# First two pairs of a three-layer feature-crossing kernel: rotations and the first replicated output made by TensorE from 0/1 matrices

## The chip, the cores and the metric

One NeuronCore of a Trainium2 chip runs the whole program. The metric is the device time of one execution in microseconds (us); the time given for a kernel is the median over its runs. Five engines work side by side and meet only at semaphores: TensorE (PE, matrix products into PSUM), VectorE (DVE), ScalarE (ACT), GpSimd (POOL) and SyncE (SP, which here only issues DMAs and waits).

## The reference

The input `x0` has 2048 rows of 32 features with 16 values each. Three layers follow, each with a weight W of shape 32 x H x 64 (H is 32 in the first layer, 64 in the other two):

```python
x0 = embeddings            # (2048, 32, 16)
xk = x0
for W in (W0, W1, W2):
    xk = relu(einsum('bmd,bhd,mhk->bkd', x0, xk, W))
    outs.append(sum(xk, axis=2))
return concatenate(outs, axis=1)     # (2048, 192)
```

For each row b and each position d, every product `x0[m] * xk[h]` is formed and all of them are summed with the weight `W[m, h, k]`. So a layer is a matrix product whose contraction runs over all pairs (m, h); its right side has to be made first, by elementwise products. All of it is in float32.

## The kernel before

**Tiling.** The 2048 x 16 columns (b, d) are cut into 32 "pairs" of 1024 columns; a pair is two blocks of 512. For a layer, the pairs (m, h) are cut into "units" of 128 partitions. A unit is one elementwise product of two tiles of 128 x 1024: a rotated copy of x0, `x0rot[:, slot, a, :]`, whose partition 32q + r holds feature (r + 4a + q) mod 32, and `xk` replicated four times over the partitions. Eight rotations a = 0..7 cover all m. In layer 0 the products x0[m] x0[h] are symmetric, so five units do (a = 0..4, weights `w0 + w0t`); layers 1 and 2 have 64 outputs, so two halves (s = 0, 1) and 16 units each. On PE one unit is two matmuls, one per block, whose outputs take 64 columns each and lie in different halves of `acc`; float32 makes two MATMUL instructions of each.

**Who does what.** SP copies x from DRAM twice, one copy below the other, into a scratch tensor `x0_twice` (`make_twice`), so that any rotation is one window of 32 rows. From it SP loads the rotations into `x0rot` (`load_group`, line 200; three slots, one pair each) in five groups, `LOADS = [(0, 1), (2, 3), (4,), (5,), (6, 7)]`. Each group has four DMAs, one for every q, and one semaphore `x_landed[slot][group]`. The plain replicated x0 comes by `load_rep` (line 193) into `x0rep`. ACT puts the second factor in place: in layer 0 it copies `x0rep` to PSUM (`xk0`, line 487); in layers 1 and 2 it takes the relu of the accumulator (line 430) and copies its two halves of 32 rows four times: `half1` in SBUF (for POOL), `xk0` in PSUM and `xk1` in PSUM (lines 445 and 474). DVE forms the products of layer 0 and ten units of each later stage, two units an instruction (line 376, buffers `zv`, three deep); POOL forms the other six (line 314, `zp`). PE multiplies them (line 571). DVE also sums over d (line 342).

**Order.** Two pairs make a period of six stages, `STAGES`. The first period has five of them: stage 0 (layer 0, pair 0), stage 2 (layer 0, pair 1), stage 3 (layer 1, pair 0), stage 4 (layer 1, pair 1), stage 5 (layer 2, pair 0). Every engine's program is written out by hand in this order, and every engine runs its own program strictly in order. PE's order inside a stage of layer 1 or 2 is `PE_ORDER`: first the first DVE chunk ("v", 0), then the first POOL chunk ("g", 0), and so on. After the first period the same code runs in a loop, three periods a turn.

**The order of the loads at the start** (SP, lines 219 to 235). Pair 0's groups 0 to 2, half of each issued by SP and half by ACT; x0rep of pair 1; the weights w1; pair 1's groups 0 to 2; then groups 3 and 4 of pair 0 and of pair 1; then the copies and loads for pair 2. Nothing but the end of the two copies holds this queue, and most of it is issued long before it lands.

Of the kernel before, what the change touches and what calls it, by code (L numbers as in the profile page):

```python
# [20 lines left out]
B, M, D, K = 2048, 32, 16, 64  # L21
Q = 4
# [5 lines left out]
A0 = 5  # L28
# [19 lines left out]

PE_ORDER = [("v", 0), ("g", 0), ("v", 1), ("v", 2), ("g", 1), ("v", 3), ("v", 4), ("g", 2)]
PE_ORDER0 = [("v", 0), ("v", 1), ("v", 2)]  # L50


class When:
# [73 lines left out]
def build(nc, xt, w0, w0t, w1, w2, out):  # L127
# [7 lines left out]
    with ctx:  # L135
        def sb(name, shape):
            return ctx.enter_context(nc.sbuf_tensor(name, shape, f32))
# [18 lines left out]
        w_sb = {1: sb("w1_sb", [128, A, 2, K]), 2: sb("w2_sb", [128, A, 2, K])}  # L156
        sums = sb("sums", [128, RING, 3, BB])
        rows = sb("rows", [128, RING, 3, BB])

        xk0 = [ps(f"xk0_{i}", [128, PAIRW]) for i in range(2)]  # L160
        xk1 = ps("xk1", [128, PAIRW])
# [16 lines left out]
        act_summed = [sem(f"act_summed{i}") for i in range(2)]  # L178
        rows_turned, rows_free = sem("rows_turned"), sem("rows_free")
        out_stored, end_stored = sem("out_stored"), sem("end_stored")  # L180


        by_row = out.rearrange("(blk pair b) (l s k) -> blk s b pair l k", blk=2, b=BB, l=3, s=2)
# [22 lines left out]
        def _(sp):  # L206
# [88 lines left out]
        @block.gpsimd  # L295
        def _(pool):
            nc.gpsimd.memset(w0_sb[:, 4, :], 0.0).then_inc(w0_zeroed, 1)  # L297
            nc.gpsimd.memset(w0t_sb[:], 0.0).then_inc(w0_zeroed, 1)  # L298

            def stage(w, k):  # L300
# [31 lines left out]
        def _(dve):  # L332
# [23 lines left out]
            def stage(w, k):  # L356
# [6 lines left out]
                for c, (s, a) in enumerate(chunks):  # L363
# [2 lines left out]
                        dve.wait_ge(xk0_ready[half_of(w, k)], w.n(per, c0 + 1))  # L366
                    if s == 1:
                        dve.wait_ge(xk1_ready, w.n(4, big_ord(k) + 1))
                    if layer < 2:
                        for g, n in loads_of(w, range(a, a + na), times):  # L370
                            dve.wait_ge(x_landed[slot][g], n)
# [8 lines left out]
                    if c == 0:  # L380
                        if k >= 2 and not (w.tc == 0 and k == 3):
                            sum_over_d(w, k - 2)
                        elif k < 2 and w.tc > 0 and not (w.tc == NPERIOD):
                            sum_over_d(When(w.tc - 1, w.u), k + 4)

            def period(w):
                for k in range(6):
                    if not (w.tc == 0 and k == 1):
                        stage(w, k)
                if w.tc > 0:  # L390
                    turn_period(w)

            period(When(0))
# [16 lines left out]
        def _(act):  # L410
# [67 lines left out]
            def fill_x0(w, k):  # L478

                e = STAGES[k][1]  # L480
                per, c = set_ord(w, k)
                act.wait_ge(rep_landed[e], w.n(16 * Q, 16 * Q))
                if w.u is not None or 3 * w.tc + c > 0:
                    kb, back = user_before(w, k)
                    act.wait_ge(zv_ready, vec_made(w.back(back), kb, half0_chunks(kb)))
                for blk in range(2):
                    last = nc.scalar.copy(xk0[k % 2][:, BLK * blk:BLK * blk + BLK],  # L487
                                          x0rep[:, e, BLK * blk:BLK * blk + BLK])
                last.then_inc(xk0_ready[k % 2], 1)

            def period(w):
                first = w.tc == 0
                before = When(w.tc - 1, w.u)
                if not first:
                    fill_half1(w, 1)
                fill_x0(w, 0)
                if not first:
                    fill_xk0(w, 1)
                    relu(before, 5)
                    fill_xk1(w, 1)  # L500
                if first:
                    fill_x0(w, 2)
                relu(w, 0)
                if not first:
                    fill_x0(w, 2)
                if first:
                    fill_xk0(w, 3)
                fill_half1(w, 3)
                if not first:
                    fill_xk0(w, 3)  # L510
                fill_xk1(w, 3)
                if not first:
                    relu(w, 1)
# [17 lines left out]
            for g in range(3):  # L531
                load_group(act, 0, 0, g, range(2, Q))
            period(When(0))
# [14 lines left out]
        def _(pe):  # L548
# [25 lines left out]

            def period(w):
                for k in range(6):
                    if not (w.tc == 0 and k == 1):
                        if w.tc == 0 and k == 3:
                            pe.wait_ge(w12_landed[1], 16)
                        if w.tc == 0 and k == 5:  # L580
                            pe.wait_ge(w12_landed[2], 16)
                        stage(w, k)

            pe.wait_ge(w0_summed, 1)
            period(When(0))
# [29 lines left out]
```

## Time and profile before

| what | value |
|---|---|
| median of 3 runs | 1056.58 us (1055.75 to 1057.59) |
| the profiled execution | 1056.36 us |
| span of its instructions | 1054.5 us |
| PE busy | 1023.5 us (97%) |
| DVE, POOL, ACT busy | 948.3, 872.4, 775.9 us |
| PE waiting for products of DVE | 26.2 us |
| DMA, mean over the span | 155 GB/s |

The span runs from the first to the last instruction of the profiled execution. PE is busy for nearly all of it; the rest of its time lies at the start. An engine's "busy" counts only its own work, and the idle time before an instruction is put down to what ended it. DMA engines are shared by all queues: their share of busy time in a stretch says whether transfers wait for each other.

### The profile page before, as it was taken

The page shows a single profiled execution, that of the slowest core. Times are in us where ns is not written, and L with a number is a line of the kernel's source. Part 1 is how long each engine was busy: PE and PEld are TensorE (multiplying, and loading weights), DVE is VectorE, ACT ScalarE, POOL GpSimd, SP SyncE. Part 2 cuts the span into 40 slices and gives each one's busy share as a digit, 9 for nine tenths or more (in the row PEclk, how much of TensorE's full clock was granted, in tenths as well). Part 3 has the DMA queues.
Part 4 walks back from the last instruction along what each step waited for, and adds up shares of the span by engine and source line. Part 5 has one row for each costly group of instructions (what it writes and reads, how often), then busy time and mean ns, then how long its engine had stood idle before and what let it go on. Part 6 is the DMA issues. An engine that isn't in the chain of part 4 may idle for free.

```text
span 1054.5 us, 16347 instructions
## 1 busy us (share of the span) xinstructions
PE 1023.5 (97%) x4736; PEld 340.5 (32%) x4736; DVE 948.3 (90%) x531; ACT 775.9 (74%) x1313; POOL 872.4 (83%) x198
## 2 busy tenths in 40 slices
PE   2799999999999999999999999999999999999998
PEld 0243333333333333333333333333333333333332
DVE  2889899898999999899998998989899898998986
ACT  2786878776787776877878786777877778777782
POOL 0798978969889797878969788797888898789695
PEclk9899999999999999999999999999999999999999
DMA  9979479393874839659286782938859196692500
GB/s 238 250 186 233 111 172 212 73 227 84 201 183 107 196 92 234 139 130 235 69 189 148 178 205 66 232 89 194 191 118 237 39 228 147 151 223 59 126 1 8
DMA packets 67459, 163.51 MB, mean 155 GB/s; under 512 B 27936, under 2 KB 28192, under 8 KB 67360
## 3 DMA queue, kind: packets, MB, share of 16 engines
q1 hardware_dynamic: 66304, 160.49, 65.9%
q10 hardware_dynamic: 1056, 1.84, 0.6%
q8 instruction: 45, 0.74, 0.3%
q14 instruction: 54, 0.44, 0.1%
HBM read 160.69 MB, written 9.96 MB: 162 GB/s over the span
## 4 chain that ended last, share of the span: by engine, by line
PE 89%; issue 3%; DVE 2%; ACT 2%; DMA 2%; SPq 1%; ACTq 0%; DVEq 0%
PE acc L571 89%; DVE zv L376 2%; DMA x0rot<-x_twice 2%; ACT half L445 1%; SPq L200 1%; ACT xk L487 0%; DVE sums L342 0%; DMA x_twice<-xt 0%; SPq L193 0%; ACT act_sb L430 0%; DVEq L374 0%; SPq L213 0%; SPq L226 0%; ACTq L534 0%; DVE rows L348 0%
## 5 line engine op out<-in xcount | busy, mean ns | idle before, releaser
L314 POOL TENSOR_TENSOR zp<-x0rot,half 128x2048 f32<-128x2048 f32 x192 | 871.8, 4571 | 169.8 <-ACT half L445 168.6
L376 DVE TENSOR_TENSOR zv<-x0rot,xk 128x2048 f32<-128x2048 f32 (+1 forms) x416 | 894.0, 2199 | 91.0 <-ACT xk L445 58.3
L571 PE MATMUL acc<-zv,w_sb 128*64 128x512 f32 x3200 | 726.0, 596 | 27.0 <-DVE zv L376 26.2
L571 PEld LDWEIGHTS acc<-zv,w_sb 128*64 128x64 f32 x3200 | 229.1, 137 | 490.9 <-issue 427.2
L571 PE MATMUL acc<-zp,w_sb 128*64 128x512 f32 x1536 | 362.4, 592 | 0.0
L445 ACT COPY xk<-act_sb 32x512 f32<-32x512 f32 x512 | 297.3, 581 | 63.4 <-DVE zv L376 57.2
L445 ACT COPY half<-act_sb 32x512 f32<-32x512 f32 x512 | 315.5, 616 | 18.6 <-issue 11.4
L430 ACT ACTIVATE act_sb<-acc 128x512 f32<-128x512 f32 x96 | 57.3, 597 | 172.7 <-PE acc L571 172.2
L571 PEld LDWEIGHTS acc<-zp,w_sb 128*64 128x64 f32 x1536 | 111.4, 137 | 218.3 <-issue 216.0
L474 ACT COPY xk<-half 128x512 f32<-128x512 f32 x128 | 70.9, 586 | 1.6
L342 DVE TENSOR_REDUCE sums<-act_sb 128x32 f32<-128x512 f32 x96 | 65.1, 678 | 5.2 <-ACT act_sb L430 5.2
L487 ACT COPY xk<-x0rep 128x512 f32<-128x512 f32 x64 | 35.4, 588 | 9.6 <-DMA x0rep<-xt 9.2
L487 ACT ACT_TABLE_LOAD x1 | 1.3, 1283 | 9.3 <-issue 9.3
L334 DVE TENSOR_TENSOR w_sb<-w_sb,w0t_sb 128x320 f32<-128x320 f32 x1 | 0.5, 493 | 7.5 <-DMA w0t_sb<-w0t 7.5
L348 DVE STREAM_TRANSPOSE rows<-sums 128x192 f32<-128x192 f32 (+2 forms) x18 | 6.2, 348 | 0.1
L297 POOL MEMSET w_sb<- 128x64 f32 x1 | 0.2, 151 | 0.3 <-POOLq L609 0.3
L298 POOL MEMSET w0t_sb<- 128x320 f32 x1 | 0.4, 364 | 0.0
L609 POOL MEMSET const-float32-0.0<- 128x1 f32 x1 | 0.1, 98 | 0.2 <-issue 0.2
L609 POOL MEMSET const-bfloat16-1.0<- 128x1 bf16 x1 | 0.1, 102 | 0.0
L609 POOL MEMSET const-uint8-127<- 128x1 uint8 x1 | 0.1, 102 | 0.0
L609 POOL MEMSET const-float32-1.0<- 128x1 f32 x1 | 0.1, 98 | 0.0
## 6 DMA issues: line engine op xcount, KB each, us to landing
x0rot<-x_twice SPq DMA_DIRECT2D x380, 256.0 KB, 7.8
x0rot<-x_twice SPq DMA_DIRECT2D x254, 128.0 KB, 8.4
x0rep<-xt SPq DMA_DIRECT2D x126, 128.0 KB, 3.0
x_twice<-xt SPq DMA_DIRECT2D x64, 128.0 KB, 10.2
out<-rows SPq DMA_DIRECT2D x124, 12.0 KB, 6.6
x0rot<-x_twice ACTq DMA_DIRECT2D x4, 256.0 KB, 6.9
w_sb<-w SPq DMA_DIRECT2D x2, 512.0 KB, 17.1
x0rep<-xt ACTq DMA_DIRECT2D x2, 128.0 KB, 2.8
```

The lines of the kernel that those rows point to most:

```text
L200: eng.dma_start(x0rot[M * q:M * q + M, slot, a0:a0 + na, :], src).then_inc(x_landed[slot][g], 16)
L298: nc.gpsimd.memset(w0t_sb[:], 0.0).then_inc(w0_zeroed, 1)
L314: i = nc.gpsimd.tensor_tensor(zp[:, zi], x0rot[:, slot, CH * c:CH * c + CH, :], half1[:, o % 2, :].unsqueeze(1).to_broadcast([128, CH, PAI ...
L334: nc.vector.tensor_tensor(w0_sb[:], w0_sb[:], w0t_sb[:], ALU.add).then_inc(w0_summed, 1)
L342: nc.vector.tensor_reduce(sums[:, (2 * w.tc + dp) % RING, layer, :], act_sb[:, h, :].rearrange("p (b d) -> p b d", d=D), axis=AX.X, op=ALU ...
L348: nc.vector.transpose(rows[:, at, layers, :], sums[:, at, layers, :]).then_inc(rows_turned, 1)
L376: i = nc.vector.tensor_tensor(zv[:, z % NZV, 0:na], x0rot[:, slot, a:a + na, :], xk[:, :].unsqueeze(1).to_broadcast([128, na, PAIRW]), ALU ...
L430: nc.scalar.activation(act_sb[:, h, :], acc[h][:, :], ACT.Relu).then_inc(act_ready[h], 1)
L445: last = nc.scalar.copy(dst[32 * q:32 * q + 32, BLK * blk:BLK * blk + BLK], act_sb[row:row + 32, parity, :])
L474: last = nc.scalar.copy(xk1[:, BLK * blk:BLK * blk + BLK], half1[:, o % 2, BLK * blk:BLK * blk + BLK])
L487: last = nc.scalar.copy(xk0[k % 2][:, BLK * blk:BLK * blk + BLK], x0rep[:, e, BLK * blk:BLK * blk + BLK])
L571: last = nc.tensor.matmul(acc[half_of(w, k)][K * blk:K * blk + K, :], lhsT, z[:, i, BLK * blk:BLK * blk + BLK], start=first, stop=end)
```

## The change

- Layer 0 of the first two pairs no longer takes rotations 0 to 3 from `x0rot`. PE makes each of them from `x0rep` with a 0/1 matrix (`turn`, 32 rows by 128 columns, one matmul for each block), in one of the PSUM buffers `xk0[0]`, `xk0[1]`, `xk1`. DVE multiplies that with `x0rep` in SBUF, one unit an instruction (`first_unit`). Rotation 4 is still read from `x0rot`.
- The replicated output of layer 0, pair 0, is made by PE with another 0/1 matrix (`spread_half`), in `xk0[1]` and `xk1`; ACT copies `xk1` to `half1`. For pair 1 and all later stages ACT makes the copies as before.
- POOL makes the 0/1 matrices at the start, with two memsets and seven selections.
- SP loads in another order: x0rep of pair 1 early; of pair 0 group 2 first, then 0, w1, 1, 3, 4; then all groups of pair 1, from 0 to 4. ACT's share of pair 0's loads has the same new order.
- The rest of the first period (stages 3 to 5) and the loop are as they were.

Core of the diff:

```diff
@@ SP
             make_twice(0)
             load_rep(sp, 0, 0, range(2))
+            load_rep(sp, 1, 1)
             make_twice(1)
             wait_twice(0)
-            for g in range(3):
+            for g in (2, 0):
                 load_group(sp, 0, 0, g, range(2))
-            load_rep(sp, 1, 1)
             sp.dma_start(w_sb[1][:], w1).then_inc(w12_landed[1], 16)
+            load_group(sp, 0, 0, 1, range(2))
+            for g in (3, 4):
+                load_group(sp, 0, 0, g)
             wait_twice(1)
-            for g in range(3):
+            for g in range(len(LOADS)):
                 load_group(sp, 1, 1, g)
-            for p in range(2):
-                for g in range(3, len(LOADS)):
-                    load_group(sp, p, p, g)
...
@@ POOL
+            nc.gpsimd.memset(pick[:], 0.0).then_inc(pick_made, 1)
+            for i, base in enumerate((-32, 0, 32)):
+                pool.wait_ge(pick_made, i + 1)
+                nc.gpsimd.affine_select(out=pick[:], in_=pick[:], compare_op=ALU.not_equal, fill=1.0, base=base,
+                                        pattern=[[-Q, TURNS], [-1, Q], [-1, M]], channel_multiplier=1).then_inc(pick_made, 1)
...
@@ DVE
+            def first_unit(p, a):
+                z = 3 * p + a // 2
+                dve.wait_ge(rep_landed[p], 16 * Q)
+                if a < TURNS:
+                    dve.wait_ge(turned, TURNS * p + a + 1)
+                    x = turn_buf[TURN_BUF[TURNS * p + a]][:, :]
+                else:
+                    dve.wait_ge(x_landed[p][2], 16 * Q)
+                    x = x0rot[:, p, a, :]
...
+                i = nc.vector.tensor_tensor(zv[:, z % NZV, a % 2, :], x, x0rep[:, p, :], ALU.mult)
...
+            def first_period():
+                w = When(0)
+                for a in range(A0):
+                    first_unit(0, a)
+                first_unit(1, 0)
+                first_unit(1, 1)
+                sum_over_d(w, 0)
+                for a in range(2, A0):
+                    first_unit(1, a)
+                for k in (3, 4, 5):
+                    stage(w, k)
...
@@ ACT
+            def first_period():
+
+                act.wait_ge(zv_ready, len(VEC_CHUNKS0))
+                act.sem_inc(xk0_ready[0], 1)
+                relu(When(0), 0)
+                act.wait_ge(xk1_ready, 1)
+                for blk in range(2):
+                    last = nc.scalar.copy(half1[:, 0, BLK * blk:BLK * blk + BLK], xk1[:, BLK * blk:BLK * blk + BLK])
+                last.then_inc(half1_ready, 1)
+                act.wait_ge(zv_ready, 2 * len(VEC_CHUNKS0))
+                act.sem_inc(xk0_ready[0], 1)
+                rest(When(0))
...
@@ PE
+            def turn(p, a):
...
+                for blk in range(2):
+                    last = nc.tensor.matmul(turn_buf[TURN_BUF[m]][:, BLK * blk:BLK * blk + BLK],
+                                            pick[M * blk:M * blk + M, a, :, :],
+                                            x0rep[M * blk:M * blk + M, p, BLK * blk:BLK * blk + BLK], start=True, stop=True)
+                last.then_inc(turned, 1)
...
+            def spread_half(half, dst, ready):
+                for blk in range(2):
+                    row = K * blk + 32 * half
+                    last = nc.tensor.matmul(dst[:, BLK * blk:BLK * blk + BLK], spread[row:row + 32, :, :],
+                                            act_sb[row:row + 32, 0, :], start=True, stop=True)
+                last.then_inc(ready, 1)
...
+            def first_period():
+                w = When(0)
+                pe.wait_ge(pick_made, 4)
+                for a in range(3):
+                    turn(0, a)
+                pe.wait_ge(w0_summed, 1)
+                unit(0, 0)
+                turn(0, 3)
+                unit(0, 1)
+                unit(0, 2)
+                turn(1, 0)
+                unit(0, 3)
+                unit(0, 4)
+                turn(1, 1)
+                turn(1, 2)
+                pe.wait_ge(spread_made, 5)
+                pe.wait_ge(act_ready[0], 1)
+                unit_made(pe, 1, 0)
+                spread_half(0, xk0[1], xk0_ready[1])
+                unit_made(pe, 1, 1)
+                spread_half(1, xk1, xk1_ready)
+                turn(1, 3)
+                for a in range(A0):
+                    unit(1, a)
+                pe.wait_ge(w12_landed[1], 16)
+                stage(w, 3)
+                stage(w, 4)
...
```

The queue of SP, from the first load of rotations to pair 2's copies, before. `32x2x1024` is a group of two rotations (0, 1 or 4), `32x1024` under L200 one of a single rotation (2 or 3); `x8` is eight DMAs, four for each group.

```order
L200 DMA x0rot<-x0_twice 32x2x1024 [waits twice_made0]
L200 DMA x0rot<-x0_twice 32x2x1024 x3
L200 DMA x0rot<-x0_twice 32x1024 x2
L193 DMA x0rep<-xt 32x1024 x4
L226 DMA w1_sb<-w1 128x1024
L200 DMA x0rot<-x0_twice 32x2x1024 [waits twice_made1]
L200 DMA x0rot<-x0_twice 32x2x1024 x7
L200 DMA x0rot<-x0_twice 32x1024 x8
L200 DMA x0rot<-x0_twice 32x2x1024 x4
L200 DMA x0rot<-x0_twice 32x1024 x4
```

And in the changed kernel:

```order
L208 DMA x0rep<-xt 32x1024 x6
L228 DMA x0_twice<-xt 32x1024 x2
L215 DMA x0rot<-x0_twice 32x1024 [waits twice_made0]
L215 DMA x0rot<-x0_twice 32x1024
L215 DMA x0rot<-x0_twice 32x2x1024 x2
L241 DMA w1_sb<-w1 128x1024
L215 DMA x0rot<-x0_twice 32x1024 x4
L215 DMA x0rot<-x0_twice 32x2x1024 x4
L215 DMA x0rot<-x0_twice 32x2x1024 [waits twice_made1]
L215 DMA x0rot<-x0_twice 32x2x1024 x7
L215 DMA x0rot<-x0_twice 32x1024 x8
```

Before, pair 1's groups 0 and 1 (the first eight after w1) and its group 2 (the first four of the `x8` of single rotations; the other four are pair 0's group 3) stand ahead of pair 0's groups 3 and 4. Now all of pair 0 stands ahead, and pair 1's group 2 follows as the first four of the last row.

The program of DVE, from layer 0 of pair 1 to the first chunks of stage 3, before. In brackets is what the instruction waits for; `x_landed1_2` is slot 1 (pair 1), group 2.

```order
L376 TENSOR_TENSOR zv<-x0rot,xk0_0 128x2048 [waits zv_used,x_landed1_0,xk0_ready0]
L342 TENSOR_REDUCE sums<-act_sb 128x32 [waits act_ready0]
L376 TENSOR_TENSOR zv<-x0rot,xk0_0 128x2048 [waits zv_used,x_landed1_1]
L376 TENSOR_TENSOR zv<-x0rot,xk0_0 128x1024 [waits zv_used,x_landed1_2]
L376 TENSOR_TENSOR zv<-x0rot,xk0_1 128x2048 [waits zv_used,x_landed0_0,xk0_ready1]
```

And in the changed kernel:

```order
L425 TENSOR_TENSOR zv<-xk0_1,x0rep 128x1024 [waits zv_used,turned,rep_landed1]
L425 TENSOR_TENSOR zv<-xk1,x0rep 128x1024 [waits turned,rep_landed1]
L368 TENSOR_REDUCE sums<-act_sb 128x32 [waits act_ready0]
L425 TENSOR_TENSOR zv<-xk0_0,x0rep 128x1024 [waits zv_used,turned,rep_landed1]
L425 TENSOR_TENSOR zv<-xk0_0,x0rep 128x1024 [waits turned,rep_landed1]
L425 TENSOR_TENSOR zv<-x0rot,x0rep 128x1024 [waits zv_used,x_landed1_2,rep_landed1]
L404 TENSOR_TENSOR zv<-x0rot,xk0_1 128x2048 [waits zv_used,x_landed0_0,xk0_ready1]
```

Pair 1's waits for its groups 0 and 1 are gone from this place; the wait for its group 2 stays, in the last instruction ahead of stage 3.

## Rows read from the trace of the kernel before

**Rows 1.** The page: time of PE, and its costliest group with the idle time before it.

```profile
PE 1023.5 (97%) x4736; PEld 340.5 (32%) x4736; DVE 948.3 (90%) x531; ACT 775.9 (74%) x1313; POOL 872.4 (83%) x198
L571 PE MATMUL acc<-zv,w_sb 128*64 128x512 f32 x3200 | 726.0, 596 | 27.0 <-DVE zv L376 26.2
```

**Rows 2.** Busy time in one stretch: length, engines, PE clock, DMA share, GB/s.

```profile
38.06:1050.50 1012.44, 1010.57 (x4696) 337.12 (x4696) 932.57 (x520) 760.00 (x1288) 866.47 (x191) 1.00 0.66 152
```

**Rows 3.** Waits from 0 to 75 us: total us, times, longest.

```profile
PE acc L571 <- DVE zv L376: 25.1, 4, 15.5
DVE zv L376 <- DMA x0rot<-x_twice: 15.7, 4, 8.0
```

**Rows 4.** What L571 on PE waited for after 38.1 us: us, times.

```profile
  DVE zv L376: 1.7, 4
```

**Rows 5.** Timeline of DVE: start, us, instruction, idle before and its releaser.

```profile
32.30 14.41 DVE L376 TENSOR_TENSOR zv<-x0rot,xk 128x2048 f32<-128x2048 f32 x7 [1.32 <-DMA x0rot<-x_twice]
34.50 1.22 DVE L376 TENSOR_TENSOR zv<-x0rot,xk 128x1024 f32<-128x1024 f32 x1
35.63 2.28 DVE L376 TENSOR_TENSOR zv<-x0rot,xk 128x2048 f32<-128x2048 f32 x1
```

**Rows 6.** Timeline of PE and its weight loads (PEld): the starts of bursts, and spacing.

```profile
15.54 6.71 PE L571 MATMUL acc<-zv,w_sb 128*64 128x512 f32 x20 [15.54 <-DVE zv L376]
31.41 0.26 PEld L571 LDWEIGHTS acc<-zv,w_sb 128*64 128x64 f32 x2 [0.58 <-issue]
32.26 0.26 PEld L571 LDWEIGHTS acc<-zv,w_sb 128*64 128x64 f32 x2 [0.59 <-issue]
38.06 1.94 PE L571 MATMUL acc<-zv,w_sb 128*64 128x512 f32 x8 [0.63 <-DVE zv L376]
38.52 0.17 PEld L571 LDWEIGHTS acc<-zv,w_sb 128*64 128x64 f32 x2 [0.26 <-issue]
38.94 0.17 PEld L571 LDWEIGHTS acc<-zv,w_sb 128*64 128x64 f32 x2 [0.26 <-issue]
```

**Rows 7.** DMAs on SP, one by one: issue time, then us to landing.

```profile
L200 SPq DMA_DIRECT2D x0rot<-x_twice x1: 423/423/423, 17.4 to 17.4; - x1
DMA to landing us min/median/max: 16.9/16.9/16.9
...
L200 SPq DMA_DIRECT2D x0rot<-x_twice x1: 427/427/427, 21.2 to 21.2; - x1
DMA to landing us min/median/max: 19.8/19.8/19.8
...
L193 SPq DMA_DIRECT2D x0rep<-xt x2: 421/500/580, 2.3 to 2.9; - x2
DMA to landing us min/median/max: 3.6/3.6/3.6
```

**Rows 8.** The stretches of fastest and slowest transfer, columns as in rows 2.

```profile
9.00:18.00 9.00, 2.46 (x6) 0.85 (x8) 3.59 (x2) 2.39 (x3) 0.00 (x0) 1.00 1.04 295
18.00:27.00 9.00, 4.25 (x16) 0.85 (x12) 2.12 (x2) 5.70 (x10) 0.00 (x0) 0.99 1.04 216
27.00:36.00 9.00, 4.79 (x16) 1.36 (x18) 6.59 (x5) 6.68 (x12) 3.23 (x1) 0.63 1.04 242
36.00:41.00 5.00, 4.37 (x22) 1.53 (x20) 5.00 (x3) 3.44 (x6) 5.00 (x2) 1.00 1.05 243
```

**Rows 9.** Two stretches with their granted clock, columns as in rows 2.

```profile
19.93:22.30 2.37, 2.33 (x12) 0.56 (x8) 0.19 (x1) 1.11 (x2) 0.00 (x0) 1.00 1.06 190
26.76:33.57 6.81, 3.04 (x8) 0.85 (x8) 4.16 (x3) 6.66 (x12) 0.80 (x1) 0.50 1.04 244
```

**Rows 10.** Timeline of ACT: the relu of layer 0, pair 1.

```profile
37.48 0.60 ACT L430 ACTIVATE act_sb<-acc 128x512 f32<-128x512 f32 x1 [3.66 <-PE acc L571]
```

**Rows 11.** POOL: lines of the page.

```profile
L314 POOL TENSOR_TENSOR zp<-x0rot,half 128x2048 f32<-128x2048 f32 x192 | 871.8, 4571 | 169.8 <-ACT half L445 168.6
L298 POOL MEMSET w0t_sb<- 128x320 f32 x1 | 0.4, 364 | 0.0
```

More of the change, by code:

```diff
@@ L158, in build @@
         rows = sb("rows", [128, RING, 3, BB])
+        pick = sb("pick", [2 * M, TURNS, Q, M])
+        spread = sb("spread", [128, Q, 32])
         xk0 = [ps(f"xk0_{i}", [128, PAIRW]) for i in range(2)]
@@ L180, in build, with unit_made @@
         out_stored, end_stored = sem("out_stored"), sem("end_stored")
+        pick_made, spread_made = sem("pick_made"), sem("spread_made")
+        turned, half_made = sem("turned"), sem("half_made")
+        turn_buf = [xk0[0], xk0[1], xk1]
+        def unit_made(eng, p, a):
+            if a % 2 == 0 and a < A0 - 1:
+                eng.wait_ge(half_made, 2 * p + a // 2 + 1)
+            else:
+                eng.wait_ge(zv_ready, 3 * p + a // 2 + 1)
         by_row = out.rearrange("(blk pair b) (l s k) -> blk s b pair l k", blk=2, b=BB, l=3, s=2)
@@ L298, in _ @@
             nc.gpsimd.memset(w0t_sb[:], 0.0).then_inc(w0_zeroed, 1)
+            nc.gpsimd.memset(pick[:], 0.0).then_inc(pick_made, 1)
[3 more added lines that the diff above has]
+                                        pattern=[[-Q, TURNS], [-1, Q], [-1, M]], channel_multiplier=1).then_inc(pick_made, 1)
+            nc.gpsimd.memset(spread[:], 0.0).then_inc(spread_made, 1)
+            for i, base in enumerate((0, -32, -64, -96)):
+                pool.wait_ge(spread_made, i + 1)
+                nc.gpsimd.affine_select(out=spread[:], in_=spread[:], compare_op=ALU.not_equal, fill=1.0, base=base,
+                                        pattern=[[0, Q], [-1, 32]], channel_multiplier=1).then_inc(spread_made, 1)
             def stage(w, k):
@@ L368, in stage @@
                         dve.wait_ge(xk1_ready, w.n(4, big_ord(k) + 1))
+                        if w.tc == 0 and k == 3:
+                            dve.wait_ge(half1_ready, 1)
                     if layer < 2:
@@ L384, in stage @@
                             sum_over_d(When(w.tc - 1, w.u), k + 4)
+            def first_unit(p, a):
[4 more added lines that the diff above has]
+                    x = turn_buf[TURN_BUF[TURNS * p + a]][:, :]
+                else:
+                    dve.wait_ge(x_landed[p][2], 16 * Q)
+                    x = x0rot[:, p, a, :]
+                if a % 2 == 0 and z >= NZV:
+                    dve.wait_ge(zv_used, z + 1 - NZV)
+                i = nc.vector.tensor_tensor(zv[:, z % NZV, a % 2, :], x, x0rep[:, p, :], ALU.mult)
+                i.then_inc(half_made if a % 2 == 0 and a < A0 - 1 else zv_ready, 1)
+            def first_period():
[9 more added lines that the diff above has]
+                    stage(w, k)
             def period(w):
                 for k in range(6):
[L388 to L393, printed above, removed]
+                    stage(w, k)
+                turn_period(w)
+            first_period()
             with dve.Fori(0, TRIPS) as u:
@@ L482, in fill_x0 @@
                 act.wait_ge(rep_landed[e], w.n(16 * Q, 16 * Q))
[L483 to L485 removed]
+                kb, back = user_before(w, k)
+                act.wait_ge(zv_ready, vec_made(w.back(back), kb, half0_chunks(kb)))
                 for blk in range(2):
@@ L491, in period, with rest @@
             def period(w):
-                first = w.tc == 0
                 before = When(w.tc - 1, w.u)
-                if not first:
-                    fill_half1(w, 1)
+                fill_half1(w, 1)
                 fill_x0(w, 0)
[L497 to L502, printed above, removed]
+                fill_xk0(w, 1)
+                relu(before, 5)
+                fill_xk1(w, 1)
                 relu(w, 0)
[L504 to L507, printed above, removed]
+                fill_x0(w, 2)
                 fill_half1(w, 3)
-                if not first:
-                    fill_xk0(w, 3)
+                fill_xk0(w, 3)
                 fill_xk1(w, 3)
-                if not first:
-                    relu(w, 1)
+                relu(w, 1)
+                rest(w)
+            def first_period():
[9 more added lines that the diff above has]
+                rest(When(0))
+            def rest(w):
                 relu(w, 2)
@@ L530, in _ @@
             act.wait_ge(twice_made[0], 32)
-            for g in range(3):
+            for g in (2, 0, 1):
                 load_group(act, 0, 0, g, range(2, Q))
-            period(When(0))
+            first_period()
             with act.Fori(0, TRIPS) as u:
@@ L576, in period @@
                 for k in range(6):
[L577 to L585, printed above, removed]
+                    stage(w, k)
+            def turn(p, a):
+                m = TURNS * p + a
+                pe.wait_ge(rep_landed[p], 16 * Q)
+                users = [n for n in range(m) if TURN_BUF[n] == TURN_BUF[m]]
+                if users:
+                    unit_made(pe, *divmod(users[-1], TURNS))
+                for blk in range(2):
[3 more added lines that the diff above has]
+                last.then_inc(turned, 1)
@@ new lines, in unit @@
+            def unit(p, a):
+                unit_made(pe, p, a)
+                for blk in range(2):
+                    last = nc.tensor.matmul(acc[0][K * blk:K * blk + K, :], w0_sb[:, a, :],
+                                            zv[:, (3 * p + a // 2) % NZV, a % 2, BLK * blk:BLK * blk + BLK],
+                                            start=a == 0, stop=a == A0 - 1)
+                if a % 2 or a == A0 - 1:
+                    last.then_inc(zv_used, 1)
+            def spread_half(half, dst, ready):
+                for blk in range(2):
+                    row = K * blk + 32 * half
+                    last = nc.tensor.matmul(dst[:, BLK * blk:BLK * blk + BLK], spread[row:row + 32, :, :],
+                                            act_sb[row:row + 32, 0, :], start=True, stop=True)
+                last.then_inc(ready, 1)
@@ new lines, in first_period @@
+            def first_period():
[25 more added lines that the diff above has]
+                stage(w, 4)
+                pe.wait_ge(w12_landed[2], 16)
+                stage(w, 5)
```

3 lines of the change are left out of this document (added).

## The prediction

> **What bounds the kernel now.** I read the page first. PE is busy for 97% of the span, and nearly all that it waits is put down to DVE's products, 26.2 us [rows 1]. The table by stretch says where: from 38.06 us on PE is busy for 1010.57 of 1012.44 us [rows 2], and in all that time it waits 1.7 us for DVE [rows 4]. The waits up to 75 us hold the other 25.1 us, four waits, the longest 15.5 us; behind them stands DVE, which waits 15.7 us in four waits for the loads of x0rot [rows 3]. So the time of this kernel is the moment at which PE begins the first stage of layer 1 (stage 3, at 38.06 us), plus a stretch in which PE does not stop. A change of the start is worth what it moves this moment, and nothing behind it gives the shift back.
>
> What sets 38.06? The timeline of DVE: it waits until 32.30 for pair 1's group 1, and then runs seven products in a row [rows 5]. The first is pair 1's units 2 and 3, the second, from 34.50, its unit 4, and the third, from 35.63, the first chunk of stage 3; it ends at 35.63 + 2.28 = 37.91, and PE starts 0.15 us later [rows 5, 6]. The loads are late since there is a backlog: in every stretch from 9 to 41 us the DMA engines are busy throughout (share 1.03 to 1.05, 216 to 295 GB/s) [rows 8]. A DMA issued at 17.4 us, the last of pair 1's group 2, lands 16.9 us later, at 34.3; the one issued at 21.2, the last of pair 0's group 4, lands 19.8 us later, at 41.0 [rows 7]. In this stretch a load lands when the bytes ahead of it have gone through, not when it was issued.
>
> **The change, part by part.**
>
> *Layer 0 made by TensorE.* Its earliest start is the landing of x0rep, 2.9 + 3.6 = 6.5 us [rows 7]; the SP queue is the same up to there. The 0/1 matrices are POOL's. By the nearest rows a memset costs 0.364 / 320 = 1.14 ns a column and a product 4.571 / 2048 = 2.23 ns [rows 11], so a selection over 512 columns is 0.6 to 1.1 us, and the memset and three of them 2.3 to 4.0 us, done by about 5.2 us; I take no delay. PE then has, ahead of pair 1's unit 4, fifteen steps in its own order up to the last turn: eight turns, two spreads, five units. Each is two pairs of instructions of 512 columns. A pair that runs side by side starts 0.85 us after the last at the low clock and 0.43 at the high one (32.26 - 31.41, 38.94 - 38.52 [rows 6]), so a step is 1.7 or 0.86 us. If the clock rises 4.4 us after the burst's start, as it did in the first burst (from 15.54, full clock granted by 19.93 [rows 6, 9]), the steps end at 6.6 + 4.4 + 12.4 x 0.86 = 21.7 us; with some 3 us of hand-overs to DVE and ACT on the way, 25 us. Bounds: if the two blocks of a turn or spread run one after the other, each of the ten costs twice, and the end is at 6.6 + 4.4 + (8.7 x 1.71 + 5 x 0.86) + 3 = 33 us. No row here has a matmul with 32 rows, so both ends stand; I take the low one. What hides either is the wait for x0rot below, with 8 us to spare at the worst of these ends.
>
> The Trainium skill's page "TensorE: Matmul & The Clock Gate" (Part 3: Packing small matmuls) has matmuls on different row groups run concurrently. By it a turn costs 0.86 us warm; this is the low end, and no run here shows it yet.
>
> *DVE.* Six instructions of two units or one become ten of one unit, 1.22 us each with a start-to-start of 1.13 (34.50 to 35.63 [rows 5]). That is 5 x 1.13 a pair; it ends with the turns, long before 41, and costs nothing.
>
> *ACT.* In period 0 it loses four copies of x0rep and, for stage 3, sixteen copies of 32 rows and two of xk1; it gains two. They lay before 38 us and are hidden in both kernels: nothing. POOL gets its `half1` some 10 us earlier, and its first product of stage 3 too. PE's order puts DVE's chunk ("v", 0) ahead of it, so this gives nothing either.
>
> *The order of the loads.* This part decides. DVE runs in order, and the last instruction before its stage 3 is pair 1's unit 4. It still reads x0rot, and waits for pair 1's group 2. That group now stands behind all of pair 0 and pair 1's groups 0 and 1. What has to go through before its last DMA lands is just what had to go through before the last of pair 0's group 4: both copies, both x0rep, w1, all of pair 0, pair 1's groups 0 to 2. No transfer is left out. With the same bytes in the same saturated stretch it lands at 41.0 us, not 34.3 [rows 7]. Now the chain: DVE starts unit 4 at 41.0, the first chunk of stage 3 at 41.0 + 1.13 = 42.1, ends it at 44.4, and PE starts stage 3 at 44.55. That is 6.5 us after 38.06. Queued behind the wait on DVE is all of stage 3; behind unit 4 on PE, stage 3 as well; behind PE, ACT's relu of pair 1 and with it the `half1` and `xk0` of stage 4. In the trace before, ACT's relu of pair 1 came 0.6 us ahead of PE's stage 3 (37.48 [rows 10] against 38.06) and the rest followed without a stop of PE; the new relu comes about 0.4 us ahead, so this chain moves along and adds nothing.
>
> *The clock.* PE has nothing to do from about 25 to 42 us. After the first burst, which ended at 15.54 + 6.71 = 22.25, the clock was at half from 26.76 to 33.57, while the second burst was already running [rows 6, 9]. That burst came before stage 3 and took the low clock upon itself. Now the first work after the idle time is unit 4 (42.15, 1.7 us cold) and, from 44.55, stage 3. With the two delays that the trace has, 4.4 us for the first burst and 3.05 for the second (30.5 to 33.57), full clock comes at 45.2 to 46.6, so 0.65 to 2.0 us of stage 3 run at half speed and lose half of that: 0.3 to 1.0 us. I take 0.8. The half-clock stretch of rows 9 was 6.8 us long; if the clock stays down that long after 42.15, 4.4 us of stage 3 run slow and the loss is 2.2.
>
> *Sum.* +6.5 + 0.8 = +7.3 us on the profiled execution's 1056.36 is 1063.7. This execution is 0.2 us below the median of 1056.58, so I say 1063.8. The landing is known to about 1.5 us either way (the transfers are mixed in another order, and the last DMA of a group is late by one place or another), the clock from 0.3 to 2.2: from 1056.4 + 5.0 + 0.3 = 1061.7 to 1056.4 + 8.0 + 2.2 = 1066.6.
>
> **Rivals.**
>
> *The transfers run faster in the new order.* For it: the stretch 9 to 18 us moved 295 GB/s, the other three 216 to 243 [rows 8]. Against: the engines were no busier there, and the DMAs are the same. At 295 GB/s all along, the 8.0 MB of 9 to 41 us (9 x 295 + 9 x 216 + 9 x 242 + 5 x 243 over 1000) would have gone through at 9 + 27.1 = 36.1, and the shift would be 36.1 - 34.5 = 1.6 us and the clock's 0.8: 1058.8. For no change at all the group must land at about 34.
>
> *Pair 1's unit 4 does not hold DVE.* Then stage 3 starts when layer 0 made by PE is done: DVE at about 25, PE at about 27.7, 10.4 us earlier. Pair 0 would have landed by 41.0 less 2.6 MB at 240 GB/s, 30 us, in time for the chunks that need it, and stage 4 would lose about 1 us to pair 1's last group at about 48. That is 1047. It decides if group 2 is on the chip by 34, and the kernel is faster from there on. Against it stands the queue: its eight DMAs of groups 0 and 1 are ahead, and nothing reorders them.
>
> *The new work is itself late.* Turns one after the other leave `half1` at about 30, so that POOL's three products of 4.57 us [rows 11] run until about 44 and lie beside unit 4 on DVE, which has both inputs in SBUF. If one of them has to wait for the other, up to 4.6 us come on top, half of it on average: 1066. If moreover the clock never rises for these thin matmuls, fifteen steps take 10 x 3.42 + 5 x 1.71 = 42.8 us, end at 52 with the hand-overs, and stage 3 begins 15 us or more late: 1073. For it: PE's steps and DVE's alternate, so each is a hand-over. Against: 8 us of room.
>
> The Trainium skill, page "SBUF — State Buffer" (SBUF: two separate sides), says that a DVE instruction with two SBUF inputs and a GpSimd one that reads SBUF exclude each other for a whole instruction. By it the rival's 4.6 us are real wherever the two meet; no row here shows the meeting, as DVE's products took one input from PSUM.
>
> **How the numbers follow.** The forecast has 0.80, its own range 1061.7 to 1066.6. The late prologue has 0.09, faster transfers 0.06, the unheld stage 3 0.05. Below 0.2% (2.1 us) either way is what a measurement of this kernel can't tell from no change; the faster transfers lie half inside it: same 0.04. Faster is 0.05, slower 0.91. The range goes from 1060.5, a landing 2.7 us early, to 1067.0, which takes in part of the collision.
>
> **What would show it.** In the new trace DVE's longest wait is before a product of 128 x 1024 out of x0rot, ended by the load of x0rot at 39.5 to 42 us, with layer 0's turns over by 33. PE starts stage 3 at 43 to 46, at half clock for its first 0.5 to 2 us. PE idles 15 us or more before that, and behind it the stretch to the end is as long as before (1012.4 us). A turn's step by its weight loads' spacing says which end holds. I am wrong if group 2 of pair 1 lands before 38, if PE stops again after stage 3 has begun, or if the turns last until 40.

## The result and the profile after

| | before | after |
|---|---|---|
| median | 1056.03 us (6 runs, 1054.58 to 1057.59) | 1060.47 us (6 runs, 1060.44 to 1061.48) |
| profiled execution / its span | 1056.36 / 1054.5 us | 1060.45 / 1058.6 us |
| PE begins stage 3 | 38.06 us | 44.35 us |
| from there to PE's last end | 1012.4 us | 1010.2 us |

The change makes the kernel slower: ratio 1.0045, 95% interval 1.0035 to 1.0056. The predicted 1063.8 us has the right sign and is 3.3 us too high: the measured time lies at the lower end of the stated range (1060.5) and below the range that the forecast gave itself in its sum (1061.7 to 1066.6).

Timeline of DVE and POOL after, from 27 to 46.5 us: start, duration, instruction, idle time before it and what ended it.

```profile
27.50 13.43 POOL L340 TENSOR_TENSOR zp<-x0rot,half 128x2048 f32<-128x2048 f32 x3 [21.19 <-ACT half L564]
28.22 1.22 DVE L425 TENSOR_TENSOR zv<-xk,x0rep 128x1024 f32<-128x1024 f32 x1 [1.38 <-PE xk L644]
39.80 2.21 DVE L425 TENSOR_TENSOR zv<-x0rot,x0rep 128x1024 f32<-128x1024 f32 x1 [10.36 <-DMA x0rot<-x_twice]
41.93 6.67 DVE L404 TENSOR_TENSOR zv<-x0rot,xk 128x2048 f32<-128x2048 f32 x3
```

The last product of layer 0 that takes a rotation made by PE is over at 29.4 us (28.22 + 1.22). Then DVE waits 10.36 us for one load, pair 1's group 2, where in the kernel before the last such wait ended at 32.30 [rows 5]. The DMA itself, on SP (issue time, then us to landing):

```profile
L215 SPq DMA_DIRECT2D x0rot<-x_twice x1: 431/431/431, 19.2 to 19.2; - x1
DMA to landing us min/median/max: 20.6/20.6/20.6
```

19.2 + 20.6 = 39.8; before, the same group's last DMA landed at 34.3 [rows 7]. The timeline of PE:

```profile
6.94 5.49 PE L644 MATMUL xk<-x0rep,pick 32*128 32x512 f32 x12 [6.94 <-DMA x0rep<-xt]
16.27 3.52 PE L652 MATMUL acc<-zv,w_sb 128*64 128x512 f32 x8
28.04 3.65 PE L652 MATMUL acc<-zv,w_sb 128*64 128x512 f32 x16
42.06 1.98 PE L652 MATMUL acc<-zv,w_sb 128*64 128x512 f32 x4 [10.37 <-DVE zv L425]
44.35 3.13 PE L628 MATMUL acc<-zv,w_sb 128*64 128x512 f32 x8 [0.32 <-DVE zv L404]
```

The three first turns are twelve instructions in 5.49 us. The work that PE made from them ends at 31.69; the four instructions of unit 4 follow at 42.06, and stage 3 at 44.35, against 38.06 before [rows 6]. The granted clock by stretch (length, busy time of PE, PEld, DVE, ACT, POOL, clock, DMA share, GB/s):

```profile
19.50:36.50 17.00, 11.50 (x50) 3.62 (x48) 5.40 (x5) 2.38 (x4) 9.01 (x3) 1.00 1.04 226
36.60:46.75 10.15, 4.37 (x10) 1.15 (x12) 6.95 (x4) 2.60 (x5) 4.33 (x1) 0.50 1.03 254
44.35:1054.57 1010.22, 1010.22 (x4696) 335.43 (x4696) 932.48 (x520) 760.74 (x1288) 858.13 (x189) 1.00 0.66 151
```

The clock is at half when stage 3 begins; from then on PE is busy for all of 1010.22 us, while the same work took 1012.4 us before [rows 2]. This is what the prediction did not have.

### The profile page after: what moved, and what is told of

The parts are those of the page before. It is cut to its first block, busy times and chain, and to the rows that moved or that the text cites. A ratio compares the mean times of both kernels' runs of the same rounds, so it can differ in the third digit from the quotient of the medians.

```text
span 1058.6 us, 16441 instructions
## 1 busy us (share of the span) xinstructions
PE 1036.3 (98%) x4776; PEld 342.9 (32%) x4776; DVE 949.8 (90%) x535; ACT 764.6 (72%) x1293; POOL 876.2 (83%) x207
## 4 chain that ended last, share of the span: by engine, by line
PE 95%; DMA 2%; SPq 2%; issue 0%; DVE 0%; ACT 0%; DVEq 0%
PE acc L628 95%; DMA x0rot<-x_twice 2%; SPq L215 1%; SPq L208 0%; SPq L228 0%; DVE zv L404 0%; DVE sums L368 0%; ACT act_sb L482 0%; SPq L241 0%; DVE rows L374 0%; DVE zv L425 0%; SPq L223 0%; DVEq L424 0%; DVEq L402 0%
## 5 line engine op out<-in xcount | busy, mean ns | idle before, releaser
L404 DVE TENSOR_TENSOR zv<-x0rot,xk 128x2048 f32<-128x2048 f32 (+1 forms) x410 | 882.8, 2200 | 72.9 <-ACT xk L497 58.1
L497 ACT COPY xk<-act_sb 32x512 f32<-32x512 f32 x504 | 292.7, 581 | 67.1 <-DVE zv L404 61.1
L497 ACT COPY half<-act_sb 32x512 f32<-32x512 f32 x504 | 310.7, 616 | 7.8 <-ACT act_sb L482 0.9
L538 ACT COPY xk<-x0rep 128x512 f32<-128x512 f32 x60 | 33.2, 588 | 0.4
L652 PE MATMUL acc<-zv,w_sb 128*64 128x512 f32 x40 | 13.1, 785 | 10.4 <-DVE zv L425 10.4
L644 PE MATMUL xk<-x0rep,pick 32*128 32x512 f32 x32 | 11.8, 859 | 7.6 <-DMA x0rep<-xt 6.9
L425 DVE TENSOR_TENSOR zv<-xk,x0rep 128x1024 f32<-128x1024 f32 x8 | 9.8, 1222 | 8.8 <-PE xk L644 8.8
L425 DVE TENSOR_TENSOR zv<-x0rot,x0rep 128x1024 f32<-128x1024 f32 x2 | 3.4, 1712 | 10.4 <-DMA x0rot<-x_twice 10.4
L644 PEld LDWEIGHTS xk<-x0rep,pick 32*128 32x128 f32 x32 | 3.8, 251 | 14.7 <-issue 14.7
```

The lines of the kernel that those rows point to most:

```text
L404: i = nc.vector.tensor_tensor(zv[:, z % NZV, 0:na], x0rot[:, slot, a:a + na, :], xk[:, :].unsqueeze(1).to_broadcast([128, na, PAIRW]), ALU ...
L425: i = nc.vector.tensor_tensor(zv[:, z % NZV, a % 2, :], x, x0rep[:, p, :], ALU.mult)
L497: last = nc.scalar.copy(dst[32 * q:32 * q + 32, BLK * blk:BLK * blk + BLK], act_sb[row:row + 32, parity, :])
L644: last = nc.tensor.matmul(turn_buf[TURN_BUF[m]][:, BLK * blk:BLK * blk + BLK], pick[M * blk:M * blk + M, a, :, :], x0rep[M * blk:M * blk + ...
L652: last = nc.tensor.matmul(acc[0][K * blk:K * blk + K, :], w0_sb[:, a, :], zv[:, (3 * p + a // 2) % NZV, a % 2, BLK * blk:BLK * blk + BLK], ...
```

## Experiments

The kernel before, run again beside each experiment, took 1055.6 to 1055.85 us. One execution of each run has a profile; its time can differ from the median, and starts and stretches below are those of that execution.

### The order of the loads: e1 and e2

e1 is the changed kernel with this edit on SP:

```diff
             load_group(sp, 0, 0, 1, range(2))
+            wait_twice(1)
+            load_group(sp, 1, 1, 2)
             for g in (3, 4):
                 load_group(sp, 0, 0, g)
-            wait_twice(1)
-            for g in range(len(LOADS)):
+            for g in (0, 1, 3, 4):
                 load_group(sp, 1, 1, g)
```

> The changed kernel with one edit: SP loads pair 1's group 2 ahead of pair 0's groups 3 and 4, so that DVE's last unit of layer 0 no longer waits behind all of pair 0 and pair 1's groups 0 and 1. Theory (the load order is what makes the change slow): the group lands by about 25 us, DVE no longer waits for it, and its unit 4 of pair 1 can start at 29.4. If a POOL product (one runs from 27.5 to 32.0) excludes a DVE product with both inputs in SBUF, unit 4 ends at about 33.1 and PE begins stage 3 at 35.5; if not, at 32.9. TensorE's clock stays up, which saves the 1.2 us that the changed kernel loses. Time 1060.5 - 8.9 - 1.2 = 1050.4 with the exclusion, 1047.9 without. Rival (the order of the loads is of no matter, the layer 0 made by TensorE is too slow by itself): stage 3 begins no earlier than 42, time within 2 us of 1060.5.

Measured: 1051.21 us, ratio to before 0.9958 (0.9948 to 0.9969). The product and POOL's beside it:

```profile
28.77 19.06 POOL L341 TENSOR_TENSOR zp<-x0rot,half 128x2048 f32<-128x2048 f32 x4 [22.46 <-ACT half L565]
30.63 3.75 DVE L426 TENSOR_TENSOR zv<-x0rot,x0rep 128x1024 f32<-128x1024 f32 x1
36.72 1.94 PE L629 MATMUL acc<-zv,w_sb 128*64 128x512 f32 x8 [1.21 <-DVE zv L405]
```

Between 20 and 75 us no wait of DVE or PE for a load is left: one place in a queue turns 4 us of loss into 5 us of gain. Stage 3 begins at 36.7 instead of the 35.5 of the theory. 0.8 us of that is PE's first turn, which started at 7.78 instead of 6.94 for the landing of x0rep. The other 0.4 us come from the clock: the same instructions between that turn and `half1` took that much longer at the low level, so POOL's first product started at 28.77 and not at 27.50. Unit 4 ended 1.04 us after that product (28.77 + 4.57), which is what the theory with the exclusion says.

e2 has all loads in the order of before:

```diff
-            load_rep(sp, 1, 1)
             make_twice(1)
             wait_twice(0)
-            for g in (2, 0):
+            for g in range(3):
                 load_group(sp, 0, 0, g, range(2))
+            load_rep(sp, 1, 1)
             sp.dma_start(w_sb[1][:], w1).then_inc(w12_landed[1], 16)
...
```

> The changed kernel with the loads in the order of the kernel before (SP and ACT). Pair 1's group 2 lands at about 34.3 us instead of 39.7. Theory (the wait for this group sets stage 3): without an exclusion between POOL and DVE, unit 4 of pair 1 runs from 34.3 to 35.5 and PE begins stage 3 at 37.9, time 1060.5 - 6.4 = 1054.0. With the exclusion, unit 4 stands behind a POOL product until about 36.5 and ends at 37.6, and PE begins stage 3 at 40.0: 1056.1. Rival (layer 0 by TensorE is itself the bound): stage 3 stays near 44.

Measured: 1055.12 us (1051.1 to 1059.5 over 10 runs), ratio 0.9998 (0.9982 to 1.0014); in the profiled execution (1054.99 us) stage 3 begins at 39.8, as the theory with the exclusion had it (40.0).

```profile
34.76 2.68 DVE L425 TENSOR_TENSOR zv<-x0rot,x0rep 128x1024 f32<-128x1024 f32 x1 [0.99 <-DMA x0rot<-x_twice]
39.78 1.94 PE L628 MATMUL acc<-zv,w_sb 128*64 128x512 f32 x8 [1.21 <-DVE zv L404]
```

So layer 0 by TensorE, with the old order of loads, gains nothing, and with the new order it loses. No run puts another order of loads under the kernel before, so how much of e1's gain needs layer 0 by TensorE is not shown.

### The meeting with POOL: e5

```diff
+                if w.tc == 0 and k == 3:
+                    pool.wait_ge(zv_ready, 2 * len(VEC_CHUNKS0))
                 pool.wait_ge(half1_ready, w.n(4, o + 1))
```

> The changed kernel with one wait more: POOL begins its products of stage 3 only after DVE has made all of layer 0, so that no POOL product lies beside DVE's unit 4 of pair 1. Theory (a POOL product that reads SBUF holds off a DVE product with both inputs in SBUF until it ends): unit 4 takes 1.22 us instead of 2.21 and PE begins stage 3 some 1.0 us earlier, at 43.3, time 1059.5. Rival (unit 4 is long by itself, from reading x0rot where a load has just landed): it stays at 2.2 us, time 1060.5. If POOL's later start (41 instead of 27.5 us) reaches PE, it stops inside stage 3 for its last POOL chunk.

Measured: 1060.46 us, ratio 1.0042 (1.0027 to 1.0057).

```profile
40.43 1.23 DVE L427 TENSOR_TENSOR zv<-x0rot,x0rep 128x1024 f32<-128x1024 f32 x1 [9.92 <-DMA x0rot<-x_twice]
41.73 9.09 POOL L342 TENSOR_TENSOR zp<-x0rot,half 128x2048 f32<-128x2048 f32 x2 [35.43 <-DVE zv L427]
```

The same product, out of the same freshly loaded tile, takes 1.23 us when no POOL product lies beside it, and the rival falls. In the changed kernel, e1 and e2 it began while one ran and ended 1.0 to 1.1 us after that one's end: 42.01 against POOL's 27.50 + 13.43 = 40.93 in the changed kernel. The forecast time (1059.5) was missed: the median did not move. In the profiled execution the load landed 0.6 us later (40.4 against 39.8), and stage 3 began at 44.0 instead of 44.35; a shift of 0.35 us is less than its runs differ (1059.5 to 1061.1).

The Trainium skill, "SBUF — State Buffer" (SBUF: two separate sides), has a DVE instruction with two SBUF inputs and a GpSimd one that reads SBUF lock each other out for a whole instruction. The trace agrees: 2.21 against 1.23 us.

### What came back after stage 3: e3 and e4

Waits from 60 us on (total, times, longest), in before:

```profile
ACT half L445 <- issue: 11.4, 4, 2.9
PE acc L571 <- DVE zv L376: 1.1, 3, 0.5
```

And in the changed kernel, two of its longest of ACT and DVE:

```profile
ACT act_sb L482 <- PE acc L628: 160.3, 78, 3.9
DVE zv L404 <- PE acc L628: 14.6, 31, 1.0
```

In before, ACT stands still four times for 2.9 us while nothing holds it that the profile shows. All four are at the jump back to its loop's start: 3.0 to 3.2 us from the branch to the next instruction in the trace. In the changed kernel this takes 0.2 to 0.3 us, and it has neither the row of ACT's idle time nor one of PE waiting for DVE. Its ACT program has 19 instructions fewer ahead of the loop. e3 gives them back, e4 adds 112 to the kernel before:

```diff
@@ e3, ACT's first_period
+                for _ in range(19):
+                    act.sem_inc(pad, 1)
                 act.wait_ge(zv_ready, len(VEC_CHUNKS0))
@@ e4, ACT's period of before
                 if first:
+                    for _ in range(112):
+                        act.sem_inc(pad, 1)
                     fill_x0(w, 2)
```

> The changed kernel with 19 more instructions on ACT ahead of its loop (increments of a semaphore that nobody waits for, while ACT is idle), which is as many as the change took away there. Theory (the 3.4 us that came back after stage 3 are ACT's jumps back to the start of its loop, 3.1 us each before and 0.2 us after, and it is the place of the loop in the program that decides): four jumps cost about 3 us each again, PE stops some 0.7 us at each, time 1060.5 + 3.1 = 1063.6. Rival (the stops went away since ACT stands later against PE after the late start): the jumps stay at 0.2 us and the time at 1060.5.

Measured: 1064.61 us, ratio 1.0082 (1.0065 to 1.0098), 4.1 us above the changed kernel. From stage 3 to PE's end it now takes 1013.8 us, of which 1.6 are lost to the low clock at its start; without them it is 1012.2 against the changed kernel's 1009.0. The waits are back:

```profile
ACT half L498 <- issue: 11.2, 4, 2.9
PE acc L631 <- DVE zv L405: 1.7, 4, 0.5
```

The jumps take 3.0 to 3.2 us again. Stage 3 also began later, at 45.7, since the awaited load landed at 41.15. The rival falls by other runs too: e1 and e9, with the ACT program of the changed kernel, begin stage 3 at 36.7 and 30.0, earlier than before's 38.06, and their stretches from there take 1009.6 and 1009.2 us. So the late start is not what took the stops away.

> The kernel before with 112 more instructions of the same kind on ACT, in its idle time between the two copies of x0rep (11.7 to 20.9 us), which moves its loop by 112 places. Theory (place of the loop): if the loop of 362 instructions then lies within two blocks of 256, its jumps back cost 0.2 us instead of 3.1 and the four stops of PE go: 1056.0 - 3.1 = 1052.9, with stage 3 beginning at 38.1 as before. Rival (the jump always costs 3.1 us where PE is early): no change, 1056.0. If the 112 instructions do not fit in the idle time the start shifts by what they take over it.

Measured: 1055.83 us, ratio 1.0003 (0.9993 to 1.0012): no change, where 1052.9 was forecast. ACT's jumps do take 0.3 us, and its row of 11.4 us is gone, as the theory says. But stage 3 did not begin at 38.1 as before:

```profile
33.58 10.01 DVE L377 TENSOR_TENSOR zv<-x0rot,xk 128x2048 f32<-128x2048 f32 x5 [1.52 <-DMA x0rot<-x_twice]
39.34 1.94 PE L574 MATMUL acc<-zv,w_sb 128*64 128x512 f32 x8 [0.62 <-DVE zv L377]
```

DVE's wait for the load of x0rot ended 1.3 us later than in before (33.58 against 32.30), and stage 3 with it. Whether the added instructions or chance did that, one profile does not say. The stretch from stage 3 falls by 1.5 us only (1010.9 against 1012.4). The trace shows why. In before PE's matmuls break off seven times: four times, 1.8 us in all, behind ACT's jumps, and three times, 1.1 us in all, at PE's own. In e4 the four behind ACT's jumps are gone, but PE breaks off at each of its own four, for 0.3 to 0.6 us and 1.7 us in all. PE's own jump takes 4.2 to 4.5 us there; in the changed kernel it takes 3.4 to 3.9 us and PE breaks off nowhere.

So the place of ACT's loop is shown to make its jump cheap or dear, and in the changed kernel the 19 instructions are worth about 3 us in the stretch from stage 3. What makes PE's own jump longer or shorter stays open.

### Where the clock rises: e6 to e9

e6 has all five rotations of layer 0 made by TensorE, and no product of layer 0 reads x0rot:

```diff
-TURNS = 4
-TURN_BUF = [0, 1, 2, 0, 1, 2, 0, 0]
+TURNS = 5
+TURN_BUF = [0, 1, 2, 0, 1, 2, 1, 0, 0, 0]
```

with the two turns put into PE's order.

> The changed kernel with all five rotations of layer 0 made by TensorE (two more turns), so that layer 0 reads no x0rot at all; loads as in the changed kernel. Theory (the wait for pair 1's group 2 and the meeting with POOL are all that holds stage 3 back): DVE's last product of layer 0 ends at 31 to 32 us, PE begins stage 3 at about 34.0 with the clock up. From e1, where it began at 36.7 and the time was 1051.2: 1048.5. Rival (layer 0 by TensorE or the loads behind it become the bound): stage 3 begins after 36.7, or PE stops inside stage 3 or 4 for loads, time 1051 or more.

Measured: 1056.66 us, ratio 1.0008 (0.9995 to 1.002). The forecast (1048.5) was missed by 8.2 us and the rival holds: stage 3 begins at 42.0. Clock by stretch:

```profile
29.70:42.00 12.30, 9.52 (x44) 2.46 (x41) 7.72 (x7) 2.19 (x4) 7.91 (x2) 1.00 1.04 238
```

Full clock (2.4 GHz) is first granted at 29.66, 22 us after the first turn, though PE was busy for nearly all of them. Before that no clock is recorded; that it was the low level (1.2 GHz) shows in how long a turn takes before and after, and in the spacing of the changed kernel's weight loads:

```profile
22.95 2.08 PE L640 MATMUL xk<-x0rep,pick 32*128 32x512 f32 x4
33.43 1.13 PE L640 MATMUL xk<-x0rep,pick 32*128 32x512 f32 x4 [0.58 <-DVE zv L421]
```

```profile
8.78 0.37 PEld L644 LDWEIGHTS xk<-x0rep,pick 32*128 32x128 f32 x2 [0.49 <-issue]
9.63 0.36 PEld L644 LDWEIGHTS xk<-x0rep,pick 32*128 32x128 f32 x2 [0.49 <-issue]
```

0.85 us apart is the low level [rows 6]. e7 adds to e6, and e8 to the changed kernel, three matmuls on a constant tile that nothing uses:

```diff
+                pe.wait_ge(warm_made, 1)
+                for _ in range(3):
+                    nc.tensor.matmul(acc[1][:, :], warm[:, 0:128], warm[:, :], start=True, stop=True)
                 pe.wait_ge(pick_made, 4)
```

> e6 with three matmuls of 128 x 128 x 512 on a constant tile ahead of the first turn (nothing uses their result), to keep PE at work from about 1.5 us. Theory (the clock rose late, 12.6 us after the first turn, since the turns are thin: 32 rows): the clock rises before 13 us, the first steps take 0.86 instead of 1.7 us each and stage 3 begins 3 to 5 us earlier than in e6: 1044 to 1046. Rival (the clock falls again during the thin turns, or rises at the same time): as e6 or up to 1 us later.

> The changed kernel with the same three matmuls ahead. Here layer 0 ends long before the awaited load, so every theory that has the load order as the bound expects no change: stage 3 at 44.3 and 1060.5, wherever the clock rises. Rival (the speed of layer 0 matters): earlier than 1059.

Measured: e7 1047.48 us, ratio 0.9913 (0.9895 to 0.9931), 1.5 us above its forecast; e8 1060.54 us, ratio 1.0043 (1.0027 to 1.0058), as forecast. e7's timeline of PE, and two stretches with their granted clock:

```profile
1.46 5.21 PE L667 MATMUL acc<-warm 128*128 128x512 f32 x6 [1.46 <-DVE warm L360]
6.78 2.84 PE L642 MATMUL xk<-x0rep,pick 32*128 32x512 f32 x12
35.02 1.94 PE L626 MATMUL acc<-zv,w_sb 128*64 128x512 f32 x8 [1.21 <-DVE zv L406]
```

```profile
6.30:23.30 17.00, 14.62 (x63) 4.47 (x64) 10.51 (x10) 2.58 (x4) 0.40 (x2) 1.00 1.03 265
23.40:30.10 6.70, 6.70 (x16) 1.25 (x13) 1.22 (x1) 0.27 (x1) 6.35 (x2) 0.50 1.03 224
```

The clock is up at 6.28, the three turns take 2.84 us instead of 5.49, and stage 3 begins 7 us earlier than in e6, at 35.0. The clock then fell again for 6.8 us from 23.34, so this is not all that a clock that stays up could give. These runs show that the three matmuls ahead bring the clock up early; that the thinness of the turns is what kept it down without them is not shown by itself.

e8 shows the other side:

```profile
22.65 13.44 POOL L341 TENSOR_TENSOR zp<-x0rot,half 128x2048 f32<-128x2048 f32 x3 [16.33 <-ACT half L566]
40.24 1.23 DVE L427 TENSOR_TENSOR zv<-x0rot,x0rep 128x1024 f32<-128x1024 f32 x1 [15.65 <-DMA x0rot<-x_twice]
```

Its layer 0 ends at 24.6, 5 us earlier, DVE then waits 15.65 us for the load, and the time stays. POOL's three products are over at 36.1 here, and unit 4 takes 1.23 us: with the clock up early the two do not meet.

e9 puts e1's queue and these matmuls together.

> e1 (pair 1's group 2 ahead of pair 0's groups 3 and 4) together with the three matmuls of e8 ahead of the first turn. Theory (what held stage 3 in e1 is the end of layer 0 and the meeting of unit 4 with a POOL product, and the end of layer 0 comes 5 us earlier with the clock up from about 5 us): POOL begins at about 22.7, unit 4 waits for its first product to end at 27.2 and ends at 28.3, PE begins stage 3 at about 30.7 instead of 36.7. Time 1051.2 - 6.0 = 1045.2; from e7, where stage 3 began at 35.0 and the time was 1047.5, 1043.2. Rival (pair 0's groups 3 and 4, which now land behind pair 1's group 2, at 26 to 31 us, become the bound): PE stops inside stage 3, 1046 or more. Rival (the meeting with POOL takes two of its products): stage 3 at 35, 1048.

Measured: 1048.09 us over 6 runs, 1045.0 to 1050.4, ratio 0.9934 (0.9921 to 0.9947). The profiled execution, the fastest, took 1045.02 us:

```profile
22.05 28.09 POOL L342 TENSOR_TENSOR zp<-x0rot,half 128x2048 f32<-128x2048 f32 x6 [15.74 <-ACT half L567]
24.07 3.57 DVE L428 TENSOR_TENSOR zv<-x0rot,x0rep 128x1024 f32<-128x1024 f32 x1
29.98 1.94 PE L631 MATMUL acc<-zv,w_sb 128*64 128x512 f32 x8 [1.21 <-DVE zv L407]
```

In this execution stage 3 at 30.0 and 1045.0 us are what the theory said (30.7, 1045.2). The median is 2.9 us above it and within 0.1 us of what the rival with stage 3 at 35 had (1048); the other five runs took 2.0 to 5.4 us more than the profiled one, and without their profiles it stays open what held them. e7 and e9 beat the kernel before by 8.2 and 7.5 us and the changed kernel by 13.0 and 12.4, and their intervals overlap, so neither is shown to be the faster.

## Why the prediction was right, and by how much it was off

- **What bounds the kernel**: right. The start of PE's stage 3 and the stretch behind it make the time.
- **The order of the loads**: right, and shown by e1 and e2. Forecast landing 41.0, measured 39.8: -1.2 us. With the same queue it landed at 40.4 in e5, 40.2 in e8 and 41.15 in e3, so an error of this size is within what one execution differs from another.
- **Unit 4**: 1.13 us from its start to the next was forecast, 2.13 measured (39.80 to 41.93). The collision was put into a rival with 0.09, for the case that turns run one block after the other. They ran side by side (5.49 us for three cold turns), yet POOL's products began only at 27.5, because the clock stayed down until 19.5, and so they reached 40.93. +1.0 us. I had let POOL's products end before 41 by giving layer 0 an end at 25 us; in e8, where the clock is up early, they do end at 36.1 and unit 4 takes 1.23 us. That the start of stage 3 came out so close (+6.3 us measured, +6.5 forecast) is in part luck: the late unit 4 made up for the early landing.
- **The clock at stage 3**: three pairs of instructions at the low level in stage 3, 2.52 us (44.35 to 46.87) instead of 1.29: 1.2 us, forecast 0.8.
- **The clock of layer 0**: wrong. I took over the 4.4 us of the first burst before; the turns and units ran for 12.6 us before it rose. The wait for the load hid it here. In e6 it cost at least 7 us (stage 3 at 42.0 against 35.0 in e7; the medians differ by 9.2).
- **"Nothing behind it gives the shift back"**: this step failed. Start and clock come to 6.3 + 1.2 = 7.5 us, as forecast (7.3), but the span grew by 4.1 only. 3.4 us came back: the stretch from stage 3, without the cold 1.2 us, is 1009.0 us against 1012.4. e3 takes 3.1 to 3.2 us of it away again with 19 idle instructions on ACT. This step, and not the start, is why the forecast was 3.3 us too high. I had counted 16 copies less on ACT as nothing, looking at their time and not at the place of the loop behind them.
- **Rivals**: faster transfers did not come (226 to 288 GB/s, landing at 39.8); the unheld stage 3 would have needed what e1 does.
- **Signs that I named**: the landing (39.8), the start of stage 3 (44.35) and the turns over by 33 came as said. Three did not: PE stood idle for 10.4 us before unit 4 and not 15 or more, since its part of layer 0 ended at 31.7; the low clock reached 2.5 us into stage 3 and not at most 2; and the stretch behind was 2.2 us shorter than before.

## What to carry over

When loads stand in one saturated queue, price a reordering by the bytes ahead of the load that the next in-order instruction waits for; moving four DMAs was worth 9 us here, while the rebuilt layer with the old order of loads was worth nothing (e2). Work that is made early is worth nothing until every operand of the last instruction ahead of the next stage is early too. Before calling removed instructions free, look at the jumps of the loop behind them.

## What the runs showed of the hardware that I had not expected

- ACT's jump back to the start of a loop of 362 instructions took 3.0 to 3.2 us or 0.2 to 0.3 us, by the loop's place in the program (e3 and e4 differ from their base in 19 and 112 idle instructions ahead of it and in nothing else). PE's own jump took 3.4 to 4.5 us, and where it took over 4 us PE's matmuls mostly broke off for 0.2 to 0.6 us.
- With thin matmuls (32 rows) mixed in, full clock was granted 12.6 us (changed kernel) and 22 us (e6) after PE began; with three full ones ahead, 4.8 us after (1.46 to 6.28). In e7 it fell again at 23.34, though PE had been busy for 14.62 of the 17.0 us before.
- A product of DVE with both inputs in SBUF waited for a running POOL product, which reads SBUF too, to end: 2.21, 2.68, 3.75 and 3.57 us (changed kernel, e2, e1, e9) instead of 1.23 (e5, e8).
- The three selections on POOL over 512 columns took 0.72 us each, and two matmuls of 32 rows in different row groups ran side by side in float32: a turn's weight loads are 0.85 us apart for each pair of instructions, as those of the full-height units at the same clock [rows 6].
